# Projection weights of a layer in six transfers over three jobs, and the shift of the values in two halves

### Which function is being tuned?

```python
def attn_layer(x, Wqkv, qs, ksc, Wo):          # x: 512 x 128, Wqkv: 128 x 3072
    q, k, v = jnp.split(x @ Wqkv, 3, -1)       # 16 heads of 64
    q, k = l2norm(q) * qs, l2norm(k) * ksc
    q, k = rotary(q), rotary(k)                # tables of cos, sin and a scale
    out = local_attention(q, k, v)             # windows of 32, each sees itself and the one before
    return out.reshape(b, n, INNER) @ Wo

for i in range(6):
    x = attn_layer(shift_tokens(x), Wqkv[i], q_scale[i], k_scale[i], Wo[i]) + x
    x = ffn_layer(shift_tokens(x), ...) + x    # layernorm, W1, gelu gate, W2

s = causal_attention(layernorm(x0), ...)       # a small attention, 16 heads of 8
out = x0 + s * silu(transformer(layernorm(x0)))
```

### What does the change do?

SyncE's single load of a layer's projections becomes six, 512 columns each (the last with the 256 columns of scales as well), the highest columns first: two in each of the jobs t = 0, 1, 2 of the layer before, behind that job's shift. Each shift of V becomes two of 512 columns, the first behind the first half of V. Semaphore counts follow.

```diff
 TIMES = {
     "sync": [
-        ("shift", 0, -36.984), ("proj", 0, -14.838), ("g_load", 0, -4.640), ("wo", 0, 43.187),
-        ("down", 0, 74.719),
+        ("shift", 0, -38.500), ("shift", 1, -36.984), ("load", 0, -36.000), ("load", 1, -28.000), ("g_load", 0, -4.640), ("wo", 0, 43.187), ("down", 0, 74.719),
     ],
...
+        PIECES = 6
+
+        def weights_in(l):
+
+            return 16 + 16 * PIECES * (l // 2)
...
+            def load_piece(l, j):
+
+                part = slice(512 * j, WO_AT if j == PIECES - 1 else 512 * j + 512)
+                sp.dma_start(wattn[:, l % 2, part], wattn_dram[128 * l:128 * (l + 1), part]).then_inc(wqkv_in[l % 2], 16)
...
                 elif kind == "shift":
 
-                    sp.wait_ge(v_ready, 2 * n + 2)
+                    half = slice(512 * i, 512 * i + 512)
+                    sp.wait_ge(v_ready, 2 * n + i + 1)
 
                     sp.wait_ge(pv_ready, past(UNITS * (n - TT) + 1))
-                    sp.dma_start(vs[W:128, t, :], v[0:128 - W, t, :]).then_inc(vs_in[t], 16)
+                    sp.dma_start(vs[W:128, t, half], v[0:128 - W, t, half]).then_inc(vs_in[t], 16)
                     if t:
-                        sp.dma_start(vs[0:W, t, :], v[128 - W:128, t - 1, :]).then_inc(vs_in[t], 16)
-                elif kind == "proj" and t == TT - 1 and l + 2 < DEPTH:
-
-                    sp.wait_ge(proj_ready, 6 * n + 6)
-                    sp.wait_ge(lt_ready, l + 1)
-                    load_projections(l + 2)
+                        sp.dma_start(vs[0:W, t, half], v[128 - W:128, t - 1, half]).then_inc(vs_in[t], 16)
+                elif kind == "load" and t < TT - 1 and 1 <= l < DEPTH - 1:
+
+                    sp.wait_ge(proj_ready, 6 * TT * l)
+                    sp.wait_ge(lt_ready, l)
+                    load_piece(l + 1, PIECES - 1 - 2 * t - i)
...
             def layer_tables(l):
 
                 pool.wait_ge(table_loaded, 16)
-                pool.wait_ge(wqkv_in[l % 2], 16 * (l // 2 + 1))
+                pool.wait_ge(wqkv_in[l % 2], weights_in(l))
...
-                            act.wait_ge(vs_in[t + 1], 32 * l)
+                            act.wait_ge(vs_in[t + 1], 64 * l)
...
                 elif kind == "proj":
-                    pe.wait_ge(wqkv_in[l % 2], 16 * (l // 2 + 1))
+                    pe.wait_ge(wqkv_in[l % 2], weights_in(l))
...
                     if i == 0:
-                        pe.wait_ge(vs_in[t], (32 if t else 16) * (l + 1))
+                        pe.wait_ge(vs_in[t], (64 if t else 32) * (l + 1))
```

### Where does the old version spend its time?

How to read it: one execution, slowest core, us unless ns; L and a number is a source line. 1 busy time by engine, 2 the same in 40 slices (tenths; PEclk the granted TensorE clock), 3 DMA queues, 4 the chain that set the end, 5 groups by cost and what they waited for, 6 DMA issues and landing times.

```text
span 531.2 us, 22532 instructions; the slowest of 8 cores (516.3 to 531.2 us)
## 1 busy us (share of the span) xinstructions
PE 494.2 (93%) x9374; PEld 363.4 (68%) x9374; DVE 393.3 (74%) x712; ACT 347.5 (65%) x668; POOL 323.1 (61%) x360
## 2 busy tenths in 40 slices
PE   4898999896999999999999999999799999999884
PEld 2476765455677777777777777777677777777773
DVE  2444427654888998888888888888688998889433
ACT  2345324543677787777877777777677787777743
POOL 3013213864886769867698666986486867867310
PEclk9989959977999999999999999999899999999976
DMA  8600000114111311213212042110421021210100
GB/s 212 200 1 2 4 1 1 31 50 162 43 43 32 132 42 43 82 33 131 85 43 78 10 156 86 43 49 35 162 82 33 15 81 33 83 34 13 43 2 20
DMA packets 8467, 32.30 MB, mean 61 GB/s; under 512 B 1264, under 2 KB 2672, under 8 KB 7600
## 3 DMA queue, kind: packets, MB, share of 16 engines
q1 hardware_dynamic: 8368, 30.87, 19.0%
HBM read 18.80 MB, written 0.26 MB: 36 GB/s over the span
## 4 chain that ended last, share of the span: by engine, by line
PE 71%; POOL 13%; issue 10%; ACT 3%; DVE 2%; DMA 1%; POOLq 0%; ACTq 0%; DVEq 0%
PE front L943 19%; PE so L1010 8%; PE tp L1019 7%; PE tq L955 6%; PE front L1042 5%; POOL rots L391 5%; PE so L981 5%; PE so L847 4%; POOL rots L383 4%; PE tp L992 3%; POOL p L403 2%; PE front L1050 2%; PE front L802 2%; PE so L974 2%; PE tp L863 1%
## 5 line engine op out<-in xcount | busy, mean ns | idle before, releaser
L943 PE MATMUL front<-wattn,x 128*128 128x512 f32 x288 | 148.4, 610 | 0.0
L667 DVE TENSOR_TENSOR rots<-front,ltable 128x1024 f32<-128x1024 f32 x96 | 115.3, 1220 | 16.3 <-PE tq L955 9.7
L391 POOL TENSOR_TENSOR rots<-rots,rn 128x512 f32<-128x512 f32 x96 | 100.2, 1045 | 42.5 <-DVE rn L691 42.5
L383 POOL TENSOR_TENSOR rots<-rots 128x512 f32<-128x512 f32 x96 | 121.7, 1276 | 0.0
L1010 PEld LDWEIGHTS so<-pT,vbuf 64*64 64x64 f32 x3072 | 51.4, 138 | 30.7 <-ACT pT L546 22.5
L516 ACT ACTIVATE sq<-front 128x512 f32<-128x512 f32 x96 | 57.4, 598 | 21.1 <-PE front L943 21.0
L403 POOL TENSOR_TENSOR p<-p,rinv 128x512 f32<-128x512 f32 x48 | 50.2, 1045 | 28.5 <-DVE rinv L717 28.5
L1010 PE MATMUL so<-pT,vbuf 64*64 64x32 f32 x3072 | 57.2, 223 | 8.9 <-issue 6.7
L955 PEld LDWEIGHTS tq<-ident,rots 128*128 128x128 f32 x384 | 44.4, 142 | 29.7 <-issue 17.8
L413 ACT ACT_TABLE_LOAD x47 | 60.3, 1283 | 1.6 <-PEq L1132 0.8
L955 PE MATMUL tq<-ident,rots 128*128 128x128 f32 x384 | 60.1, 280 | 1.0 <-POOL rots L391 1.0
(11 more groups left out here) (126 smaller groups left out, 795.2 us busy)
## 6 DMA issues: line engine op xcount, KB each, us to landing
wattn<-in_wattn SPq DMA_DIRECT2D x6, 1664.0 KB, 9.9
vbuf<-vbuf SPq DMA_DIRECT2D x24, 384.0 KB, 3.5
wffn<-in_wffn SPq DMA_DIRECT2D x6, 537.5 KB, 5.5
wattn<-in_wattn SPq DMA_DIRECT2D x6, 512.0 KB, 5.0
vbuf<-vbuf SPq DMA_DIRECT2D x18, 128.0 KB, 3.5
vbuf<-in_mask SPq DMA_DIRECT2D x1, 608.0 KB, 6.9
table<-in_table SPq DMA_DIRECT2D x1, 512.0 KB, 13.3
xtok<-in_x SPq DMA_DIRECT2D x1, 256.0 KB, 2.9
```

The lines of the kernel that those rows point to most:

```text
L383: nc.gpsimd.tensor_tensor(own, own, other, ALU.add).then_inc(added, 1)
L391: nc.gpsimd.tensor_tensor(r3, r3, rn[:, n % 2, at:at + H // 2].unsqueeze(2).broadcast_to([128, H // 2, DH]), ALU.mult).then_inc(normed, 1)
L667: nc.vector.tensor_tensor(rots[:, qk::2, part].rearrange("p k (h d) -> p k h d", d=DH), src.unsqueeze(1).broadcast_to([128, 2, H // 2, DH] ...
L943: mm(pj[:, i % 2, :], x[:, 128 * t:128 * t + 128], wattn[:, l % 2, 512 * i:512 * i + 512], start=True, stop=True).then_inc(proj_ready, 1)
```

### How long did it take before?

| | us |
|---|---|
| median of three runs | 527.83 |
| the profiled execution, its time | 533.15 |
| its span, core 6, the slowest | 531.2 |
| spans of all cores | 516.3 to 531.2 |
| TensorE busy on core 6 | 494.2 (93%) |
| VectorE, ScalarE, GpSimd busy | 393.3, 347.5, 323.1 |
| from one V shift's issue to the next, no weights moving | 16.53 to 16.55 |
| the same beside a 1,664 KB load (issued 170.43, 236.93, 304.76, 372.13) | 16.88, 17.45, 17.71, 21.04 |
| the same beside a 512 KB load (issued 220.97, 288.03, 356.84, 426.86) | 16.55, 17.31, 16.60, 16.53 |
| the same beside a 537.5 KB load (issued 254.97, 323.06, 393.75) | 16.53, 16.53, 16.58 |

### Did it help?

Change in run time: -0.79%.

The changed kernel takes 526.01 us in the median (18 runs), the kernel before 529.84 us in the median of 18 runs that include its first three. The ratio is 0.9921, 95% interval 0.9897 to 0.9945: faster by 4.2 us.

What follows compares the result with a forecast made beforehand. The prediction took TensorE, 71% of the chain of waits, to set the pace from layer 1 on. Its sum was 527.8 - 4.5 (stops) + 2.4 (table) = 525.7 us, range 520.5 to 531.5.

Steps and rivals of the forecast that it cites:

- a burst of 1,664 KB stop TensorE: TensorE's PV matmuls beside the projection-weight load: a 2.70 us stop while 1,664 KB was in flight.
- two thirds of the slowest core's 7.0 us: Job spacing beside the four long loads: 7.0 us over the 16.5 us pace, of which 4.5 us should return.
- the load competes with what feeds TensorE its instructions: Long weight load on the DMA queues: inferred to compete with TensorE's instruction feed, behind the 2.70 us stop.
- the remedy: Weight loads: three short bursts in place of each long load should return about two thirds, 4.5 us.
- The table behind the last pieces: GpSimd's next-layer table: waits about 0.8 us for the last two pieces, 0.6 us reaching TensorE, four layers, 2.4 us.
- shifting V in halves is off the path: V's shift transfers: halving them was claimed not to matter, since PV comes microseconds after the landing; no size.
- the first term: TensorE's job spacing beside the four long loads: cutting them up returns 4.5 us.
- the second: GpSimd's table waiting for the last two pieces: costs 2.4 us over four layers.
- the term of the table: GpSimd's wait ahead of the next layer's table: 0.6 us reaches TensorE in four layers, 2.4 us added.
- that of the stops: TensorE's stops beside the four long loads: 4.5 us removed.
- The rival: Pieces land 2 us later, tables lose 2 us per layer, bursts still stop TensorE: about 532.5 us; slower outcome 0.26.

### Why was the prediction right, and which step of it failed?

**What made the kernel faster.** The forecast had a burst of 1,664 KB stop TensorE, and its loss of spacing shrink when the load is cut up. That is the main cause, and it is shown. The long load of the weights held up the 16 KB packets that bring TensorE its instructions, and TensorE stood until they had come; cut into rows of 2,048 bytes (3,072 in the piece with the scales) over three jobs, the load no longer does so. In the four stretches that held a long load, the jobs were 3.53 us behind their pace in the mean of the cores (1.56 to 6.98), and 0.03 us after the change, out of 4.2 us gained in all. The shift in halves without the pieces left 3.76 us there.

**How much of it returns.** The forecast took two thirds of the slowest core's 7.0 us, 4.5 us. All of it returned: that core's stretches went from 6.98 to 0.02 us. The time is that of the slowest of eight cores, however, and they differ from one execution to the next, so 3.5 us, the mean, is the better guide. The 4.5 us came near it by luck: the share was too small and the core it was taken from the worst of the eight.

**Why the stops arise.** The forecast inferred that the load competes with what feeds TensorE its instructions, and held spreading to be the remedy. The first half is borne out. The trace lists an instruction queue, q8, with 76 packets and 1.25 MB, 16 KB each. In the kernel before and its variants there are 114 stops of 0.35 us or more for which the profile names no reason, and each ends 1.2 to 1.7 us after the end of such a packet. The stop beside the fourth load falls on the same 16 matmuls of the same job on all eight cores; the packet that goes with it starts 8.0 to 9.7 us after the job's mean matmul before the change, and 5.8 to 6.2 us after. That q8 is TensorE's is inferred, from this match and from the size. The Trainium skill, "Runtime: NRT & Kernel Launch", section "Instruction fetch mechanics", says that each engine's sequencer fetches its program through a DMA queue of its own, in blocks of 16 KiB or 256 instructions, and that this is mostly hidden. The size agrees with the packets here, and TensorE's 18,748 matmuls and weight loads would be 73 such blocks, by that page an estimate; beside the long loads it was not hidden, at 1.1 to 2.7 us for the stop that all cores share.

The second half, the remedy, is incomplete: the length of the rows mattered more than the spreading. With 1,664 KB in rows of 2,048 bytes, all issued at once, 1.67 us of added spacing were left and the ratio was 0.9942; rows of 13,312 bytes, spread over three jobs at 624 KB or less each, left 4.43 us there and a kernel that took 532.37 us at the lowest, with 40 stops on the eight cores instead of 23. Short rows and spreading together, with whole shifts, left 0.43 us, and with the shift's rows cut from 4,096 to 2,048 bytes as well 0.03 us. How much time the spreading is worth once the rows are short isn't settled, as the intervals of 0.9942 (0.9906 to 0.9978) and 0.9921 (0.9897 to 0.9945) overlap. The Trainium skill, "DMA: Bandwidth & Descriptors", section "Queues, rings and completion order", says that a DMA engine takes turns between its queues by whole packets, typically of nine or more descriptors, and drains one before it switches. The traces fit a turn of that length: before the change the packet of q8 was 3.7 us late on the slowest core, while single rows of the load took 0.5 us, so it waited for several of them, and it started when the load had nearly drained. When the packet was asked for and which rows make up one turn, no trace here shows.

**The table behind the last pieces.** The forecast had GpSimd wait 0.8 us in each of four layers, at a cost of 2.4 us. In the changed kernel the mean wait is 0.26 us, almost all in one layer, and the other spacings didn't grow (1.49 to 1.41 us). This term was wrong, and the failed step behind it is the sentence that shifting V in halves is off the path. It is off the path of the PV matmuls, as said. But the last two pieces queue behind the job's shift, and the halves send half of the shift 2.7 us earlier. With whole shifts and the same pieces, a piece took 4.4 us to land instead of 3.7, GpSimd waited 1.36 us per table, the other spacings grew by 2.4 us, and no gain was left: 0.9996 (0.9950 to 1.0042). That 2.4 us is the forecast's number, but not its mechanism: about 1.3 us of it lies in the stretches with a table or right behind one, so of 1.36 us at a table some 0.3 us reached TensorE and not three quarters, and the other 1.1 us are for the most part stops of TensorE behind late instruction packets, which whole shifts beside the pieces still caused. With the table waiting for the piece with the scales alone, GpSimd waited for nothing and the kernel was at 0.9969 (0.9946 to 0.9992). The halves are what saves the change, and they do it at both places.

**The sum.** 4.5 - 2.4 = 2.1 us was forecast, 4.2 us measured. By the spacings the first term measured 3.5 us and the second -0.1 us, together 3.6 us; the other 0.6 us lies within the interval of the ratio (2.9 to 5.5 us). So it was the term of the table, not that of the stops, that made the forecast too small. The rival, that the pieces would land later still, every layer would lose 2 us at the table and 512 KB bursts would still stop TensorE, shows in part in the run with whole shifts, where GpSimd waited 1.36 us at each table and TensorE still stopped for 1.25 us a core, and hardly in the changed kernel (0.26 us and 0.16 us).

### What carries over to other kernels?

Where an engine stops with nothing to wait for, look at what the DMA queues hold at that moment before looking at its own work, and check all cores: a stop at the same instruction on every core is not chance. If the trace lists instruction queues, see where their packets start and end beside the stop. A background load of long rows is better cut into short rows (here 2,048 bytes instead of 13,312) as well as spread; spreading long rows made this kernel stop more often (40 times on the eight cores instead of 23). When a load is cut into pieces that share one semaphore, every reader waits for the last piece, so ask who reads the first one, and what is queued ahead of the last.

### What did the runs show of the hardware?

- TensorE stood when a 16 KB packet of the instruction queue q8 came late, and resumed 1.2 to 1.7 us after the packet's end, in all 114 stops of 0.35 us or more in eight traces. One packet goes with one place in the program, the same in 31 stops of five kernels.

- A stop of TensorE cost more than its length: after 2.70 us of standing still its clock was granted at 0.53 for the next 2.6 us and 0.84 for the 3 us behind them, and the job came 4.5 us late. An estimate from these shares, 2.6 x 0.47 + 3 x 0.16 = 1.7 us, covers the rest. Windows of the kernel before, core 6:

```profile
378.60:381.40 2.80, 0.10 (x9) 0.00 (x1) 1.33 (x2) 0.00 (x0) 0.00 (x0) 1.00 0.37 149
381.40:384.00 2.60, 2.60 (x26) 2.54 (x27) 0.80 (x1) 1.46 (x4) 0.26 (x1) 0.53 0.00 0
384.00:387.00 3.00, 3.00 (x87) 2.78 (x86) 1.60 (x5) 2.95 (x6) 2.08 (x3) 0.84 0.03 5
```

- The same 1,664 KB can arrive in rows of 13,312 or of 2,048 bytes at nearly the same pace: one transfer took 7.6 to 11.3 us from issue to landing, and six pieces issued together 8.0 to 10.1 us from the first issue to the last landing (four loads on each of eight cores). Short rows cost the load little.
- Beside loads of at most 624 KB in long rows TensorE stopped for up to 2.9 us, while the 512 KB load of the output weights, in rows of 4,096 bytes, cost at most 0.8 us of spacing on core 6 of the kernel before.
